# Two small loads on another queue, and one power instruction for both roots of a group

## The diff under test

SyncE loads b and bias behind the second x group, where ScalarE had loaded them first of all. For groups 1 to 4 one power instruction over 2 x 4 columns makes both roots, when both the variances and the squares are there; it stands where the root of the squares stood, and the earlier instruction for the variances alone is gone. Consumers of 1/std wait for it. On VectorE, the column of ones of group 3 goes behind the statistics of group 5. The negations of y get a semaphore for each group, with a ScalarE variant that is not used. All other orders are kept; the tables of GpSimd and SyncE are renumbered.

```diff
-    stats_x=[None, 5, 10, 15, 21, 32, 33, 38],
+    stats_x=[None, 5, 10, 15, 21, 31, 33, 38],
-    ones_x=[22, 29, 30, 31, 65, None, None, None],
+    ones_x=[22, 29, 30, 32, 65, None, None, None],
...
-    rstd_x=[4, 5, 6, 7, 12, 13, 14, 15],
+    rstd_x=[4, None, None, None, None, 9, 10, 11],
     inv_own=[0, 1],
-    inv_x=[None, 3, 8, 10, 16, 21, 23, 24],
-    cast_yT=[2, 9, 11, 17, 18, 19, 20, 22],
+    inv_x=[None, 3, 5, 7, 12, 17, 19, 20],
+    cast_yT=[2, 6, 8, 13, 14, 15, 16, 18],
...
-    load_x=[None, 0, 1, 4, 5, 7, 8, 10],
-    load_adj=[6, 12, 13, 15, 16, 17, 19, 20],
-    load_w=[9],
-    load_y=[2, 3, 11, 14, 18, 21, 22, 23],
+    load_x=[None, 0, 1, 5, 6, 8, 9, 11],
+    load_adj=[7, 13, 14, 16, 17, 18, 20, 21],
+    load_rows=[2],
+    load_w=[10],
+    load_y=[3, 4, 12, 15, 19, 22, 23, 24],
...
-        neg_half = sb("neg_half", [P, 2 * GT], F32)
+        neg_half = sb("neg_half", [P, 2, GT], F32)
...
+        both = lambda g: g > 0 and centred(g)
+        rstd_done = lambda g: (x_inv, g) if both(g) else (x_rstd, count(lambda k: not both(k), g))
...
+            def load_rows():
+                sp.dma_start(row_in[:, D:D + 1], b.rearrange("(a d) -> a d", a=1)).then_inc(const_in, 16)
+                sp.dma_start(row_in[:, 0:D], bias.rearrange("(a d) -> a d", a=1)).then_inc(const_in, 16)
...
-            act.dma_start(row_in[:, D:D + 1], b.rearrange("(a d) -> a d", a=1)).then_inc(const_in, 16)
-            act.dma_start(row_in[:, 0:D], bias.rearrange("(a d) -> a d", a=1)).then_inc(const_in, 16)
...
             def ones_x(g):
 
-                dve.wait_ge(x_rstd, g + 1)
+                dve.wait_ge(*rstd_done(g))
...
             def inverse_root(out_, in_, ready):
-                nc.gpsimd.tensor_tensor(out_, in_, neg_half[:, 0:in_.shape[1]], ALU.pow).then_inc(ready, 1)
+                power = neg_half[:, :, :] if len(in_.shape) == 3 else neg_half[:, 0, 0:in_.shape[1]]
+                nc.gpsimd.tensor_tensor(out_, in_, power, ALU.pow).then_inc(ready, 1)
...
             def inv_x(g):
-                pool.wait_ge(x_ss[g], 1)
-                inverse_root(roots[:, g, 1, :], moments[:, g, 1, :], x_inv)
+                if both(g):
+                    pool.wait_ge(x_var, g + 1)
+                    pool.wait_ge(x_ss[g], 1)
+                    inverse_root(roots[:, g, :, :], moments[:, g, :, :], x_inv)
+                else:
+                    pool.wait_ge(x_ss[g], 1)
+                    inverse_root(roots[:, g, 1, :], moments[:, g, 1, :], x_inv)
```

More of the change, by code:

```diff
@@ L72 @@
     split_y=[28, 29, 31, 55, 59, 61, 62, 66],
+    negate_y=[None, None, None, None, None, None, None, None],
     square_y=[7, 9, 32, 57, 58, 60, 67, 76],
@@ L121 @@
 POOL_AT = dict(
-    rstd_x=[4, 5, 6, 7, 12, 13, 14, 15],
+    rstd_x=[4, None, None, None, None, 9, 10, 11],
     inv_own=[0, 1],
-    inv_x=[None, 3, 8, 10, 16, 21, 23, 24],
-    cast_yT=[2, 9, 11, 17, 18, 19, 20, 22],
-    add_yT=[25, 26, 31, 34, 35, 42, 46, 52],
-    add_y=[27, 28, 29, 37, 44, 45, 48, 49],
-    inv_y=[30, 32, 33, 38, 39, 47, 50, 51],
+    inv_x=[None, 3, 5, 7, 12, 17, 19, 20],
+    cast_yT=[2, 6, 8, 13, 14, 15, 16, 18],
+    add_yT=[21, 22, 27, 30, 31, 38, 42, 48],
+    add_y=[23, 24, 25, 33, 40, 41, 44, 45],
+    inv_y=[26, 28, 29, 34, 35, 43, 46, 47],
     low=[None, None, None, None, None, None, None, None, None, None, None, None, None, None, None, None, None,
         None, None, None, None, None, None, None, None, None, None, None, None, None, None, None],
-    len_1=[36, 40],
-    rstd_1=[41, 43],
+    len_1=[32, 36],
+    rstd_1=[37, 39],
 )
 DMA_AT = dict(
-    load_x=[None, 0, 1, 4, 5, 7, 8, 10],
-    load_adj=[6, 12, 13, 15, 16, 17, 19, 20],
-    load_w=[9],
-    load_y=[2, 3, 11, 14, 18, 21, 22, 23],
+    load_x=[None, 0, 1, 5, 6, 8, 9, 11],
[3 more added lines that the diff above has]
+    load_y=[3, 4, 12, 15, 19, 22, 23, 24],
     load_yT=[None, None, None, None, None, None, None, None],
-    store=[24, None],
+    store=[25, None],
 )
@@ L268, in two_layers @@
         yT_added, yT_negated = by_group("yT_added", by_dma), by_group("yT_negated", by_dma)
-        y_added = by_group("y_added", rows_by_dma)
+        y_added, y_negated = by_group("y_added", rows_by_dma), by_group("y_negated", rows_by_dma)
         x_h, x_ss, y_summed = by_group("x_h"), by_group("x_ss", bool), by_group("y_summed")
@@ L277, in two_layers @@
          q0_turned, q0_ready, q0_hi, q0_lo, tiles_done,
-         y_hi, yT_hi, y_lo, yT_lo, y_max, y_negated,
+         y_hi, yT_hi, y_lo, yT_lo, y_max,
          scores_ready, scores_free, exp_ready, wts_ready, lo_ready, pool_lo_ready, products_done,
@@ L285, in two_layers @@
             q0_turned q0_ready q0_hi q0_lo tiles_done
-            y_hi yT_hi y_lo yT_lo y_max y_negated
+            y_hi yT_hi y_lo yT_lo y_max
             scores_ready scores_free exp_ready wts_ready lo_ready pool_lo_ready products_done
@@ L368, in _ @@
                     load_adj(g)
+                for _ in due(DMA_AT["load_rows"], beat):
+                    load_rows()
                 for _ in due(DMA_AT["load_w"], beat):
@@ L604, in split_y, with negate_y @@
                     y_hi, 1)
+            def negate_y(g):
+                act.wait_ge(y_hi, g + 1)
+                nc.scalar.activation(vals[1][:, 1, group(g), 0:D], vals[1][:, 0, group(g), 0:D], ACT.Copy,
+                                     scale=-1.0).then_inc(y_negated[g], 1)
             def square_y(g):
@@ L684, in _ @@
                     split_y(g)
+                for g in due(SCALAR_AT["negate_y"], beat):
+                    negate_y(g)
                 for g in due(SCALAR_AT["square_y"], beat):
@@ L843, in negate_y @@
                 nc.vector.tensor_scalar(vals[1][:, 1, group(g), 0:D], vals[1][:, 0, group(g), 0:D], -1.0, None,
-                                        ALU.mult).then_inc(y_negated, 1)
+                                        ALU.mult).then_inc(y_negated[g], 1)
             def mask(i):
@@ L850, in mask @@
                     if centred(group_of(i)):
-                        dve.wait_ge(x_rstd, group_of(i) + 1)
+                        dve.wait_ge(*rstd_done(group_of(i)))
                 if i >= SLOTS and in_psum(i):
@@ L1045, in _ @@
             nc.gpsimd.memset(ident_h[:, :], 0.0)
-            nc.gpsimd.memset(neg_half[:, :], -0.5)
+            nc.gpsimd.memset(neg_half[:, :, :], -0.5)
             nc.gpsimd.memset(shift_col[:, :], LOG_SHIFT).then_inc(consts_made, 1)
@@ L1080, in add_y @@
             def add_y(g):
-                pool.wait_ge(y_negated, count(rows_by_dma, g))
+                pool.wait_ge(y_negated[g], 1)
                 pool.dma_start(vals[1][:, 1, group(g), 0:D], y_keys[g], accum_op=ALU.add).then_inc(y_added[g], 16)
```

## What the kernel has to compute

```python
h = relu(layernorm(x))                       # 4096 x 128
A = (h @ h.T) / (|h| @ |h|.T) * b
A = exp(tanh(A / 8) * 8) * adj               # adj 4096 x 4096, zeros and ones
x = x + (A / A.sum(-1)) @ h @ W.T + bias
h = relu(layernorm(x))
P = softmax(l2norm(h) @ l2norm(y).T + (1 - adj) * -1e10)
x = x + 0.5 * (P @ y) + 0.5 * h
```

## The kernel as it stood

| | |
|---|---|
| time, median of 3 (us) | 119.96 (119.55 to 120.42) |
| the profiled execution: time, span (us) | 119.16, 117.6 |
| busy: TensorE, VectorE, ScalarE, GpSimd | 87%, 88%, 73%, 49% |
| shares of the chain that ended last: TensorE, DMA, SyncE's queue | 58%, 14%, 10% |
| wait of GpSimd's roots for squares of x on VectorE (us, times) | 13.5, 5 |
| longest wait of VectorE for a load (us) | 2.8, for the core's own rows |

### Its profile

The page is one execution under the profiler, slowest core; times in us unless marked ns, Lnnn a source line. Parts: engine busy times, 40 slices in busy tenths (PEclk is TensorE's granted clock), DMA queues, the critical chain, the costliest instruction groups (busy, mean ns, idle before and its releaser), DMA issues.

```text
span 117.6 us, 3222 instructions; the slowest of 8 cores (116.9 to 117.6 us)
## 1 busy us (share of the span) xinstructions
PE 102.9 (87%) x1018; PEld 85.1 (72%) x1018; DVE 103.0 (88%) x271; ACT 86.2 (73%) x212; POOL 58.1 (49%) x67
## 2 busy tenths in 40 slices
PE   0085999999999799999977978999999999999970
PEld 0054355849597699999977956899997958779970
DVE  0459999999799989879999868999999899999952
ACT  1544999999979999999999988969696544444000
POOL 5072684892191079999019492999980050000000
PEclk9999999999999999999999999999999999999998
DMA  3599999999999999999930774058995023000002
GB/s 56 97 249 309 289 241 264 248 284 204 331 346 342 235 305 293 257 223 143 113 42 0 109 89 30 0 45 56 79 66 36 3 6 45 0 0 6 0 0 89
DMA packets 13540, 16.26 MB, mean 138 GB/s; under 512 B 4947, under 2 KB 11476, under 8 KB 12500
## 3 DMA queue, kind: packets, MB, share of 16 engines
q1 hardware_dynamic: 6704, 12.78, 37.8%
q0 software_dynamic: 6528, 3.15, 28.4%
q10 hardware_dynamic: 292, 0.13, 0.4%
HBM read 18.94 MB, written 0.26 MB: 163 GB/s over the span
## 4 chain that ended last, share of the span: by engine, by line
PE 58%; DMA 14%; SPq 10%; issue 5%; DVE 5%; ACT 5%; DVEq 0%; ACTq 0%
DMA adj<-adjT 14%; PE O L494 9%; PE S L466 8%; PE O L499 8%; PE S L467 8%; PE S L468 8%; PE O L503 8%; PE O L501 8%; SPq L335 4%; SPq L341 2%; SPq L338 2%; DVE rows L739 2%; SPq L347 1%; PE T L425 1%; ACT wts L626 1%
## 5 line engine op out<-in xcount | busy, mean ns | idle before, releaser
L626 ACT ACTIVATE wts<-S,key_scale 128x256 f32<-128x256 f32 (+1 forms) x96 | 44.9, 569 | 12.4 <-PE S L468 7.7
L1059 POOL TENSOR_TENSOR roots<-moments,neg_half 128x4 f32<-128x4 f32 (+1 forms) x17 | 18.2, 1081 | 20.9 <-DVE squares_x L768 13.5
L867 DVE TENSOR_TENSOR wts<-adj,wts 128x1024 f32<-128x1024 f32 x22 | 26.5, 1221 | 2.3 <-ACT wts L633 1.4
L466 PE MATMUL S<-q_T,keys 128*128 128x256 f16 (+1 forms) x92 | 28.0, 305 | 0.5 <-ACT wts L626 0.5
L468 PE MATMUL S<-q_T,keys 128*128 128x256 f16 (+1 forms) x92 | 28.0, 305 | 0.0
L467 PE MATMUL S<-q_T,keys 128*128 128x256 f16 (+1 forms) x92 | 28.0, 305 | 0.0
L503 PE MATMUL O<-vals,wts_lo 128*128 128x129 f16 x160 | 27.9, 219 | 0.0
L499 PE MATMUL O<-vals,wts 128*128 128x129 f16 x160 | 27.9, 221 | 0.0
L501 PE MATMUL O<-vals,wts 128*128 128x128 f16 x160 | 27.8, 218 | 0.0
L1059 POOL TENSOR_TENSOR key_scale<-y_ss,neg_half 128x4 f32<-128x4 f32 x8 | 19.8, 2656 | 11.7 <-DVE y_ss L823 11.7
L873 DVE TENSOR_TENSOR wts_lo<-wts 128x1024 f16<-128x1024 f32 x20 | 23.9, 1220 | 0.3
(11 more groups left out here) (91 smaller groups left out, 131.3 us busy)
## 6 DMA issues: line engine op xcount, KB each, us to landing
adj<-adjT SPq DMA_DIRECT2D x8, 1024.0 KB, 16.4
y_rows<-y_keys SPq DMA_DIRECT2D x8, 256.0 KB, 9.1
keys<-yT POOLq DMA_DIRECT2D x16, 128.0 KB, 9.0
rows<-x_keys SPq DMA_DIRECT2D x7, 256.0 KB, 7.5
vals<-y_keys POOLq DMA_DIRECT2D x8, 128.0 KB, 8.5
out<-x_res SPq DMA_DIRECT2D x1, 192.0 KB, 2.0
x_res<-x_own SPq DMA_DIRECT2D x1, 128.0 KB, 3.6
x_res<-x_own SPq DMA_DIRECT2D x1, 64.0 KB, 2.1
```

Of the source, the lines that this page charges most:

```text
L466: nc.tensor.matmul(o, k[:, 0, :], q[:, 0, :], start=True, stop=False)
L626: last = nc.scalar.activation(e[:, c], S[i % 2][:, c], ACT.Exp if layer else ACT.Tanh, scale=key_scale[layer][:, t0 + j:t0 + j + 1])
L867: nc.vector.tensor_tensor(tiles(wts[i % SLOTS]), a, tiles(e), ALU.mult).then_inc(wts_ready, 1)
L1059: nc.gpsimd.tensor_tensor(out_, in_, neg_half[:, 0:in_.shape[1]], ALU.pow).then_inc(ready, 1)
```

## Forecast, written ahead of the run

From 11.5 to about 60 us TensorE, VectorE and ScalarE were taken as nearly always busy. Delays of 0.1, 0.2 and 1.0 us, less 0.7, gave +0.6, put at +0.5: 120.5 us, range 119.2 to 121.4.

## On the chip

Change in run time: +1.0%.

The changed kernel took 120.72 us (median of 14; 120.47 to 121.04), the kernel before 119.55 us (median of 14 in the same comparison). The ratio is 1.0101, 95% interval [1.008, 1.0122]: slower by 1.0%. In a second comparison the same pair took 120.09 us (median of 4) and 118.31 us (median of 13), with a ratio of 1.0139 [1.0095, 1.0182]. The ratios are as recorded; the quotient of two medians can differ from them by about 0.1%. They leave out two slow executions near 135 us, one of the kernel before and one of the changed kernel with its two loads put back. The profiled execution took 120.72 us with a span of 119.2 us; TensorE, VectorE, ScalarE and GpSimd were busy for 86%, 87%, 72% and 47% of it.

A forecast was written before the change was run, and what follows sets the result against it.

The forecast's parts named there:

- ScalarE gains nothing from losing two DMA issues: Start of the kernel: dropping issues at 1.5 and 2.1 us gains nothing, as ScalarE has nothing else before 5.4 us.
- bias and b land behind the second x group, at 8.7 to 9.1 us: Loads on SyncE's queue: they follow the second x group, expected near 8.6 us, and arrive at 8.7 to 9.1 us.
- the matmul for them and the first q0 copy slip by over a microsecond: TensorE's matmul from 7.40 us, ahead of q0's transposes, and the q0 copy at 8.91 move over a microsecond later.
- 0 to 0.3 us reach the first scores: Second q0 copy, held to 10.98 us by VectorE's half, releases the first scores; only 0 to 0.3 us comes through.
- Eight columns take about 1.65 us: GpSimd's merged roots: from 0.73 us for two columns and 1.03 for four, eight take about 1.65 us.
- Near 0.2 us from group 1's scale: Group 1's scale at 14.4 us: adds near 0.2 us of delay.
- VectorE waits 1.0 us for group 3: VectorE reaches 1/std of group 3 at 22.2 us, its root ends near 23.3: a wait of 1.0 us.
- Nobody waits for group 2's root: GpSimd's group 2 root, from 19.34 to near 21.0 us: the sum holds no term for a wait on it.
- The wait for adj near 30 us takes back 0.7 us: VectorE's existing wait of 0.72 us at 30.07 us absorbs most of the group 3 delay; 0.7 us in the sum.
- Some of +0.6 us is lost in further slack, so +0.5: Whole sum: the terms give +0.6 us; some may be lost in further slack, so +0.5 us was put.
- The way to the other side: Group 3's wait hides behind transfers at 30 us; yT's casting loads start 1 to 1.5 us earlier: 119.0 us, no separate chance.

## Looking back

### Why the prediction was right on the direction and half the size

The main cause of the loss is one wait. For 1/std of group 3, VectorE's column of ones used to find a root that GpSimd had made from the variances alone, 3.7 us earlier. After the change it waits 1.38 us, on all eight cores, for an instruction that also needs group 3's squares and stands behind group 2's. Moving that one VectorE instruction behind the next masks, with all else as changed, took the kernel from 1.78 us over the one before (120.09 against 118.31 us, ratio 1.0139) to 0.33 us over (118.75 against 118.42 us, ratio 1.004). Making group 3's 1/std by itself, early, gave 118.77 us (1.0032). With b and bias loaded by ScalarE as before, moving the column took the ratio from 1.0151 to 1.0019. The kernels of each of these pairs ran on different chips, each against the kernel before on its own; the traces agree with them: from group 1's first statistics to the first copy of layer 1's sums the kernels with the wait took 54.65 us, and the one with only the column moved and the loads back on ScalarE 53.15, so the wait costs 1.50 us.

The forecast was 120.5 us, +0.5 us, "within 1%" the likeliest at 0.58. Measured were 120.72 us and +1.17 us in the comparison that was forecast (1.0101, on the edge of "slower by over 1%", which had 0.28), and +1.78 us in the second (1.0139, over it). The time of 120.5 us came close by luck: it was built on 119.96 us for the kernel before, the median of 3 runs, and the median of 14 was 119.55. Point by point:

- *ScalarE gains nothing from losing two DMA issues.* Right: its table load began at 1.56 instead of 2.46 us, and it then sat idle until 5.15 us all the same.
- *bias and b land behind the second x group, at 8.7 to 9.1 us; the matmul for them and the first q0 copy slip by over a microsecond; 0 to 0.3 us reach the first scores.* The landing was put too late for this execution: the matmul started at 7.96 us in the mean of the cores and by 8.12 on all of them, 0.45 us later than before, and the first q0 copy 0.43 us. On core 5 TensorE waited for bias 1.38 us, until 7.99 us. Other executions with the moved loads had it as late as 8.97 us on single cores. The first scores moved by 0.23 us in the mean, within the forecast: on six cores the second half of q0 still kept ScalarE waiting for TensorE, as before, and on core 5, where it didn't, the first scores came 0.9 us later (11.26 against 10.35). None of this reached VectorE: group 1's low keys came 7.23 us after its first statistics whichever queue had the loads. By the Trainium skill (DMA: Bandwidth & Descriptors, Queues, rings and completion order) a transfer's semaphore increment lands only after the earlier writes of the same DMA engine. The trace fits: issued first on ScalarE's queue the small loads were never waited for; on SyncE's, behind 512 KB and 1.7 us later, they were. In the kernel before with only these loads moved the whole cost was 0.3% (118.84 against 118.42 us).
- *Eight columns take about 1.65 us.* Right for group 3 (1.67 us), and too low for group 2, which took 2.02. Its four columns had taken 1.39 us in that place before, not the 1.03 that the forecast used, and the same 0.35 us were on top.
- *Near 0.2 us from group 1's scale.* Undersized: VectorE waited 0.45 us there on every core, and group 1's low keys moved by 0.66 us, of which 0.08 came with the loads of x. In the time this is nothing that can be seen: with this wait kept, the other removed and the loads back on ScalarE, the way from group 1's first statistics to the first copy of layer 1's sums took 53.15 us, against 53.16 before.
- *VectorE waits 1.0 us for group 3.* The right wait in the right place, and undersized: 1.38 us. VectorE's lateness of 0.66 us isn't the reason, since it moves the squares that release GpSimd and the instruction that waits alike. On the slowest core, counted from the release of group 2's root (20.14 us), VectorE was ready after 3.06 us (forecast 2.86), the root ended after 4.27 (forecast 3.96, too early mainly because group 2's root ahead of it took 2.02 us and not 1.65), and VectorE started 0.17 us behind that end, which the forecast had at nothing.
- *Nobody waits for group 2's root; the sum has no term for it.* VectorE did wait a little. That root ended at 22.16 us, just when VectorE came to its column of ones: two columns of ones took up 0.37 us, where three had taken 0.23 before, so some 0.2 us were lost (an estimate from these rows). With the 1.38 us it makes up most of the 1.73 us by which the stretch from the mask of step 0 to the masks of steps 1 to 3 grew.
- *The wait for adj near 30 us takes back 0.7 us.* Near: 0.87 us, from 2.39 us at masks 1 to 3 to 1.52 us at the norm of group 5.
- *Some of +0.6 us is lost in further slack, so +0.5.* No: 0.66 + 1.73 - 0.87 gives 1.52 us at 32 us, and the first copy of layer 1's sums was 1.57 us late.
- *The way to the other side: earlier casting loads of yT smooth the second layer.* It didn't happen: the casting load behind group 2's root was issued at 22.11 us, against 19.60 before on the same core, and the second layer took 54.8 us in both.

So the main mechanism, VectorE's wait for group 3's root, was forecast, and its terms were too small. The terms that failed are the delays through groups 1 to 3: 1.2 us in the forecast, while the stretches that hold them grew by 2.31 us (0.58 and 1.73, of which 0.45 and 1.38 are the two waits). A discount for slack that no row showed came on top.

What made the wait dear is that it stood ahead of group 2's key scale in VectorE's order. ScalarE sat idle for 2.06 us before the tanh that needs that scale, and TensorE 1.69 us for ScalarE. The one wait with room to give, for adj near 30 us, took back 0.87 us in the changed kernel; without the wait for group 3 it could take in all that the merging delays. By the Trainium skill (Perfetto Trace Analysis, Tensor Engine Instruction) VectorE and ScalarE take instructions strictly first in, first out; the trace agrees, as the statistics of group 6, whose rows had landed by 20 us, began only when the wait ended, at 24.68 us.

What stays open: by what path the moved loads cost their 0.3%, of which only 0.11 us shows between group 1's first statistics and the first copy of layer 1's sums; and why the two comparisons differ (1.17 and 1.78 us), when the changed kernel's traces in both have the same 54.65 us. The kernel before has a trace in the first only.

### What to carry to other kernels

Merging two small instructions whose inputs are ready at different times gives both results the later time. Before doing so, list who reads the early result and where it stands in its engine's order. Here GpSimd, which wasn't limiting, was busy 1.8 us less for these roots (16.7 against 14.9 us), and the kernel lost about 1.5 us, through one reader of 128 x 4 values that stood ahead of the next group's key scale. The merge was nearly free (1.0019) once that reader stood behind the next masks. When such waits are added up, take each instruction's time from the row of its own place, follow every root to its reader, and take off slack only where a row shows it.

### What was not expected of the hardware

The time of GpSimd's power instruction grows in a straight line with its columns: 0.72 us for 2 columns, 1.03 for 4, 1.67 for 8, so about 0.16 us a column over a fixed 0.4 us (worked out from these three). But the same instruction can take longer: group 2's took 1.39 us for 4 columns and 2.02 for 8 on every core, and over 4 columns of the sums for y it took 2.65 us in the mean, in the profile before and after alike. Why wasn't tried.
